# Linear attention and a gated FFN: state sums through ScalarE and GpSimd instead of identity matmuls

## The chip, the cores and the metric

The program runs on all eight cores of one Trainium2 chip. Each core has its own engines: TensorE (PE in the profile) multiplies matrices, VectorE (DVE), ScalarE (ACT) and GpSimd (POOL) work on elements, SyncE (SP) issues the transfers. Every core takes two sequences of 1024 tokens and all weights; the cores don't talk to each other. The metric is the time on the device of the slowest core, in microseconds (us), as the median of several runs.

## The reference, cut to what matters

Each sequence goes through a layer norm, a causal linear attention of 16 heads of width 16, a residual, a second layer norm, a gated FFN with a time shift, and a second residual. In the reference the attention reads:

```python
phi_q, phi_k = elu(q) + 1, elu(k) + 1             # by chunks of C tokens
KV = einsum('bnchk,bnchv->bnhkv', phi_k, vc)      # sums of one chunk
Ksum = phi_k.sum(axis=2)
S_prefix, z_prefix = exclusive cumsum over chunks of KV, Ksum
inter = einsum('bnchk,bnhkv->bnchv', phi_q, S_prefix)
attn = einsum('bnihk,bnjhk->bnhij', phi_q, phi_k) * mask
y = (inter + attn @ vc) / clip(z_inter + z_intra, 1e-6, None)
```

What matters here is the running state: a 16 x 16 matrix and a 16-vector for every head, the sum over all tokens of the sequence so far. The time at which the chunks are cut is free; the kernel takes chunks of 32 tokens.

## The kernel before, in words

The tokens go in macros of 256, eight on a core (0 to 7), four to a sequence. A macro has two tiles (t = 0, 1) of 128 tokens and a tile has four chunks; tiles are counted through as n = 2m + t, 0 to 15, and a sequence begins at n = 0 and n = 8. Every engine has its own instruction list, written out by hand as one loop over macros, and runs it strictly in order; semaphores join the engines. The order of the work is the order of these lists.

The stages of a macro i are interleaved with those of the two macros before it. TensorE in macro i does `queries(i)`, `attend(i-1, 0)`, the first FFN product of i-2, `attend(i-1, 1)`, `keys(i)`, `values(i)`, the turn (transpose) of y of i-1, the FFN gate, `turn_keys(i)`, the output projection of i-1, `scores(i, 0)`, `state_products(i, 0)`, `turn_x(i+1)`, the last FFN product of i-2, `turn_x2(i-1)`, `scores(i, 1)` and `state_products(i, 1)`.

`state_products` (L1067) makes the state sums of a tile in the PSUM tile `ps_kv` (in `bank_kv`), 128 partitions by 136: for each chunk the sum of all tokens of the tile up to and with this chunk. Sixteen products (L1081) make the tile's own sums. If the sequence did not begin with this tile, strips of the identity (L1087) then add the state that the tile before it left: a matmul of `ident` with the last chunk of `state`. `keep_state` (L698) on VectorE multiplies `ps_kv` by `pair_mask` into `state` (L706), which has a column slot for each of four head pairs, 128 by 544, zero outside the pair's own rows. `attend` (L1115) adds scores times values (L1133) and q times `state` (L1145) into `bank_y`; `normalise` (L712) divides on VectorE (`den`, `rden`, `yn`, L716 to L722). `attend(m, 1)` writes where `attend(m, 0)` wrote, so it waits for the `yn` of tile 0.

Around it stand, on VectorE: `rest_x` (L675), `rest_xk` (`xk_lo`, L780) and `rest_xr` (`xr_lo`, L788), which subtract a rounded tensor from its original so that each FP32 product runs as three products of rounded parts; `normal2` (`xn`, L753), which `turn_x2` waits for; `mix` (`xk`, `xr`, L771); and, once, `clear_pairs(1)` (L631), which zeroes the second buffer of `v_pair`. ScalarE takes products out of PSUM: `values_for_pairs` (L443) in 16 small copies a macro, `round_x` (L403), `round_xk` (`xk_hi`, L499), `raw` (L410, L411). GpSimd does little: `q_par` (L343), a power for each layer norm (`rstd`, L336), and all that it reads lies in SBUF.

## Time and profile before

| what | value |
|---|---|
| median of 3 runs (lowest, highest) | 175.2 us (174.9, 175.89) |
| the profiled execution's own time | 176.85 us |
| span of its slowest core (core 5) | 174.8 us |
| spans of all cores | 171.8 to 174.8 us |
| TensorE busy (PE) | 162.5 us, 93% |
| weight loads (PEld) | 145.4 us, 83% |
| VectorE busy | 140.8 us, 81% |
| ScalarE busy | 123.4 us, 71% |
| GpSimd busy | 32.3 us, 19% |
| chain that ended last | PE 73%, issue 9%, DVE 8%, DMA 5%, POOL 3% |

The span is the time from a core's first to its last instruction; the 2.05 us between it and the execution's own time lie around the program. The busy shares are means over a start, a steady part and an end with different limits. "Issue" is time in which an engine waited for nothing that the profile shows. In the rows below a bracket such as [0.60 <-PE bank_y L1145] says how long the engine had stood before the instruction and what it then waited for last.

### The profile page before, as it was taken

The numbers are of one execution on the slowest core, as the hardware profiler recorded it, in microseconds if no ns is written. First come the engines' busy times: TensorE is split into PE (matmuls) and PEld (weight loads), VectorE is DVE, ScalarE is ACT, GpSimd is POOL, SyncE is SP. The second block draws the span as 40 slices with busy tenths as digits, with TensorE's granted clock in tenths as the row PEclk, the third lists the DMA queues.
The fourth block names the chain that finished last, engine by engine and source line by source line (L and its number), as shares of the span: only waits on it lengthen the run. The fifth ranks groups of instructions, "written<-read, shape, count | busy, mean of one in ns | idle before, by whom it ended". The sixth has DMA issues, their size and how long they took to land.

```text
span 174.8 us, 7583 instructions; the slowest of 8 cores (171.8 to 174.8 us)
## 1 busy us (share of the span) xinstructions
PE 162.5 (93%) x3260; PEld 145.4 (83%) x3260; DVE 140.8 (81%) x381; ACT 123.4 (71%) x301; POOL 32.3 (19%) x38
## 2 busy tenths in 40 slices
PE   5689987898999999999999999999999999999892
PEld 5579876787899889988998899878998999767691
DVE  5557577798986998899889988898799976889863
ACT  8627999697469957897589866974699479724350
POOL 5104122301060105110421023100601040100200
PEclk9978999999999999999999999999999999999999
DMA  4791000001000000030003000300010001001011
GB/s 132 195 273 60 4 6 4 2 13 55 4 0 4 4 4 6 0 124 4 4 2 124 4 4 0 118 11 0 4 56 11 6 0 41 28 4 57 3 56 67
DMA packets 6849, 6.52 MB, mean 37 GB/s; under 512 B 928, under 2 KB 6816, under 8 KB 6816
## 3 DMA queue, kind: packets, MB, share of 16 engines
q1 hardware_dynamic: 6816, 6.03, 11.7%
q8 instruction: 26, 0.43, 1.0%
q14 instruction: 7, 0.06, 0.1%
HBM read 3.93 MB, written 2.10 MB: 35 GB/s over the span
## 4 chain that ended last, share of the span: by engine, by line
PE 73%; issue 9%; DVE 8%; DMA 5%; POOL 3%; SPq 1%; POOLq 0%; ACT 0%
PE bank L995 20%; PE bank L1004 12%; PE bank_scores L1109 6%; PE bank_y L1145 6%; PE bank_y L1133 5%; DMA w_nat<-in_L_attn_W_v_dram 5%; PE bank_kv L1081 4%; PE bank_y L1004 4%; PE bank L1174 3%; POOL rstd L336 2%; PE bank L1034 2%; PE bank L1064 1%; PE bank_kv L1087 1%; PE bank L1155 1%; DVE stats L646 1%
## 5 line engine op out<-in xcount | busy, mean ns | idle before, releaser
L443 ACT ACTIVATE v_pair<-bank 32x128 f32<-32x128 f32 x128 | 35.0, 274 | 2.9
L343 POOL TENSOR_TENSOR q_par<-phi_q,par_mask 128x1024 f32<-128x1024 f32 x8 | 15.1, 1894 | 66.6 <-DVE phi_q L683 66.6
L336 POOL TENSOR_TENSOR rstd<-ve,minus_half 128x2 f32<-128x2 f32 x15 | 12.6, 843 | 48.4 <-DVE ve L655 48.3
L436 ACT ACTIVATE v_state<-bank 32x512 f32<-32x512 f32 (+3 forms) x32 | 16.1, 576 | 0.1
L995 PE MATMUL bank<-xT_hi,w_hi 128*128 128x256 f32 x64 | 14.8, 314 | 0.6 <-DVE xT_lo L675 0.6
L1109 PE MATMUL bank_scores<-q_par,phi_k 32*32 32x64 f32 x1024 | 13.9, 222 | 0.1
L1109 PEld LDWEIGHTS bank_scores<-q_par,phi_k 32*32 32x32 f32 x1024 | 11.2, 103 | 2.8 <-issue 1.8
L995 PE MATMUL bank<-xT_lo,w_hi 128*128 128x256 f32 x64 | 13.4, 293 | 0.0
L693 DVE TENSOR_TENSOR probs<-bank_scores,causal 128x512 f32<-128x512 f32 x16 | 11.0, 689 | 3.0 <-PE bank_scores L1109 3.0
L995 PE MATMUL bank<-xT_hi,w_lo 128*128 128x256 f32 x64 | 13.3, 291 | 0.0
L995 PEld LDWEIGHTS bank<-xT_hi,w_hi 128*128 128x128 f32 x64 | 10.2, 198 | 2.7 <-issue 1.3
L1133 PE MATMUL bank_y<-v_pair,probs 128*32 128x68 f32 x480 | 10.2, 226 | 1.6 <-DVE yn L722 1.1
L706 DVE TENSOR_TENSOR state<-bank_kv,pair_mask 128x544 f32<-128x544 f32 x16 | 11.5, 717 | 0.3 <-PE bank_kv L1087 0.2
L471 ACT ACTIVATE relu_k<-bank 128x512 f32<-128x512 f32 x7 | 4.2, 598 | 10.4 <-PE bank L995 10.4
L1081 PE MATMUL bank_kv<-v_state,k_par 128*32 128x68 f32 x512 | 10.9, 224 | 0.1
L1133 PEld LDWEIGHTS bank_y<-v_pair,probs 128*32 128x32 f32 x480 | 7.8, 109 | 3.7 <-issue 1.5
L1145 PE MATMUL bank_y<-state,q_par 128*64 128x68 f32 x232 | 10.7, 230 | 0.0
L995 PEld LDWEIGHTS bank<-xT_hi,w_lo 128*128 128x128 f32 x64 | 10.5, 202 | 0.0
L995 PEld LDWEIGHTS bank<-xT_lo,w_hi 128*128 128x128 f32 x64 | 10.4, 200 | 0.0
L1145 PEld LDWEIGHTS bank_y<-state,q_par 128*64 128x64 f32 x232 | 8.4, 136 | 1.6
L1081 PEld LDWEIGHTS bank_kv<-v_state,k_par 128*32 128x32 f32 x512 | 8.2, 108 | 1.6 <-issue 0.2
L729 DVE TENSOR_TENSOR yT_lo<-bank,yT_hi 128x512 fp32r<-128x512 f32 x7 | 4.8, 692 | 4.7 <-ACT yT_hi L453 4.7
(195 smaller groups left out, 442.8 us busy)
## 6 DMA issues: line engine op xcount, KB each, us to landing
x_sb<-in_L_attn_x_dram SPq DMA_DIRECT2D x8, 256.0 KB, 4.7
out_dram<-out_sb SPq DMA_DIRECT2D x7, 256.0 KB, 2.2
w_nat<-in_L_attn_W_q_dram SPq DMA_DIRECT2D x1, 256.0 KB, 3.5
w_nat<-in_L_attn_W_k_dram SPq DMA_DIRECT2D x1, 256.0 KB, 7.0
w_nat<-in_L_attn_W_v_dram SPq DMA_DIRECT2D x1, 256.0 KB, 7.9
w_nat<-in_L_attn_W_o_dram SPq DMA_DIRECT2D x1, 256.0 KB, 8.5
w_nat<-in_L_ffn_W_r_dram SPq DMA_DIRECT2D x1, 256.0 KB, 8.7
w_nat<-in_L_ffn_W_k_dram SPq DMA_DIRECT2D x1, 256.0 KB, 8.9
```

Of the source, the lines that this page charges most:

```text
L336: g.tensor_tensor(out[:, :], ve[:, :], minus_half[:, :], ALU.pow).then_inc(signal, 1)
L343: g.tensor_tensor(q_par[:, m % 2].rearrange("p b g r q -> p (b g) r q"), phi_q[:, :, :].rearrange("p b (g q) -> p (b g) q", q=CHUNK).unsqu ...
L436: a.activation(v_state[rows, m % 2, :, c, :, 0:DH], heads[rows], ACT.Copy).then_inc(v_ready, 1)
L443: a.activation(v_pair[key_rows(slot, c), m % 2, c].rearrange("p t b r s w -> p (t b) r s w")[:, :, :, slot, 0:DH], pairs[c * CHUNK:(c + 1) ...
L693: v.tensor_tensor(probs[:, t].rearrange("p l h b r q -> p l (h b r) q"), bank_scores[:, :, t * half:(t + 1) * half].rearrange("p l (g q) - ...
L706: v.tensor_tensor(state[:, n % STATES].rearrange("p b c (g w) -> p (b c) g w", g=SLOTS), ps_kv.rearrange("p b (c w) -> p (b c) w", c=CHUNK ...
L995: last = mm(ps[:, m], w[:, n, c, m * P:(m + 1) * P], o[:, c], start=j == 0, stop=j == len(parts) - 1)
L1004: last = mm(ps[:, t], o[:, c, t * P:(t + 1) * P], w[:, n, c], start=j == 0, stop=j == len(parts) - 1)
L1081: last = mm(ps_kv[32 * g:32 * g + 32, blk], k_par[:, m % 2, par, t, at:at + 32], heads[:, blk, g, par], start=blk == 0 and par == 0, stop= ...
L1109: last = mm(bank_scores[key_rows(slot, c), low, at:at + 2 * CHUNK], phi_k[rows, blk, first:first + CHUNK], q_par[rows, m % 2, blk, t * CHU ...
L1133: mm(ps_y[n][rows, g:g + SLOTS], probs[:, t, c % 2, c // 2, blk, par], v_pair[:, m % 2, c, t, blk, par], start=half == 0 and blk == 0, sto ...
L1145: last = mm(ps_y[n][2 * low * CHUNK:2 * (low + 1) * CHUNK, g:g + SLOTS], q_par[:, m % 2, blk, t * CHUNKS + c].rearrange("p r q -> p (r q)" ...
```

## The change

The identity strips are gone: `state_products` leaves in PSUM only the tile's own sums and no longer waits for VectorE's `state`, but for ScalarE's copy. ScalarE copies the sums to `kv_raw` in SBUF (`copy_sums`). GpSimd adds the last chunk of the running state, or copies if the sequence begins (`run_state`), into `kv_run`. VectorE multiplies `kv_run` by the mask into `state` (`mask_state`), so this instruction now reads two tensors in SBUF. The last tile of all goes without ScalarE and GpSimd: VectorE adds out of PSUM and masks (`run_last_state`).

```diff
+            def run_state(n):
+                pool.wait_ge(kv_raw_ready, n + 1)
...
+                if n % SEQ_TILES == 0:
+                    g.tensor_copy(kv_run[:, n % 2], kv_raw[:, n % 2]).then_inc(kv_run_ready, 1)
+                else:
+                    g.tensor_tensor(kv_run[:, n % 2], kv_raw[:, n % 2], carried(n), ALU.add).then_inc(kv_run_ready, 1)
...
+            def copy_sums(n):
+                act.wait_ge(pe_kv, n + 1)
+                if n >= 2:
+                    act.wait_ge(kv_run_ready, n - 1)
+                a.activation(kv_raw[:, n % 2].rearrange("p b c w -> p b (c w)"), ps_kv, ACT.Copy)\
+                 .then_inc(kv_raw_ready, 1)
...
+            def mask_state(n):
+                dve.wait_ge(kv_run_ready, n + 1)
...
+                v.tensor_tensor(by_slot(n), wide(kv_run[:, n % 2]), slot_mask, ALU.mult).then_inc(state_ready, 1)
+            def run_last_state():
...
+                v.tensor_tensor(kv_run[:, n % 2], sums, carried(n), ALU.add).then_inc(kv_run_ready, 1)
...
                 if n >= 1:
-                    pe.wait_ge(state_ready, n)
+                    pe.wait_ge(kv_raw_ready, n)
...
-                if not fresh:
-                    before = state[:, (n - 1) % STATES, :, CHUNKS - 1]
-                    for g in range(SLOTS):
-                        last = mm(ps_kv[32 * g:32 * g + 32].rearrange("p b (c w) -> p b c w", c=CHUNKS),
-                                  ident[:, 32 * g:32 * g + 32],
-                                  before[:, :, g * VW:(g + 1) * VW].unsqueeze(2).to_broadcast([P, KB, CHUNKS, VW]),
-                                  start=False, stop=True, skip_group_check=True)
```

The calls stand like this in the lists. On ScalarE tile 0's copy follows the v_pair copies of the first two chunks, ahead of `round_x`; tile 1's copy opens the next macro, ahead of `raw` of the queries. On GpSimd tile 1's add opens the next macro and tile 0's add closes its own; `clear_keys(1)` no longer waits for the first masked scores. On VectorE tile 0's mask now stands behind `rest_x`, and tile 1's mask still opens the next macro.

The first place is VectorE from macro 0's masked scores to macro 1's first division; `state` is the mask, `v_pair` the clearing. Before:

```order
L693 TENSOR_TENSOR probs<-bank_scores,causal 128x512 [waits pe_scores]
L706 TENSOR_TENSOR state<-bank_kv,pair_mask 128x544 [waits masks_ready,pe_kv]
L693 TENSOR_TENSOR probs<-bank_scores,causal 128x512 [waits pe_scores]
L675 TENSOR_TENSOR xT_lo<-bank,xT_hi 128x512 [waits xT_hi_ready]
L706 TENSOR_TENSOR state<-bank_kv,pair_mask 128x544 [waits pe_kv]
L631 MEMSET v_pair 128x2176
L716 TENSOR_SCALAR den<-bank_y 128x16 [waits pe_y]
```

And VectorE at the same place in the changed kernel:

```order
L738 TENSOR_TENSOR probs<-bank_scores,causal 128x512 [waits pe_scores] x2
L720 TENSOR_TENSOR xT_lo<-bank,xT_hi 128x512 [waits xT_hi_ready]
L750 TENSOR_TENSOR state<-kv_run,pair_mask 128x544 [waits masks_ready,kv_run_ready]
L750 TENSOR_TENSOR state<-kv_run,pair_mask 128x544 [waits kv_run_ready]
L676 MEMSET v_pair 128x2176
L769 TENSOR_SCALAR den<-bank_y 128x16 [waits pe_y]
```

Tile 0's mask moved behind the rest of x, and the clearing still stands behind tile 1's mask, which now waits for GpSimd (kv_run_ready) and no longer for TensorE (pe_kv).

The second place is ScalarE at the same time, from macro 0's key copy to macro 1's queries; `v_pair` are the small copies of values, `kv_raw` the copies of sums. Before:

```order
L421 ACTIVATE k_par<-bank 128x16x16
L443 ACTIVATE v_pair<-bank 32x8x16 x8
L403 ACTIVATE xT_hi<-bank 128x512 [waits pe_v,pe_xT]
L443 ACTIVATE v_pair<-bank 32x8x16 x8
L410 ACTIVATE q_relu<-bank 128x512 [waits phi_q_ready,pe_q]
```

And ScalarE in the changed kernel:

```order
L455 ACTIVATE k_par<-bank 128x16x16
L485 ACTIVATE v_pair<-bank 32x8x16 x8
L465 ACTIVATE kv_raw<-bank_kv 128x136 [waits pe_kv]
L437 ACTIVATE xT_hi<-bank 128x512 [waits pe_v,pe_xT]
L485 ACTIVATE v_pair<-bank 32x8x16 x8
L465 ACTIVATE kv_raw<-bank_kv 128x136 [waits pe_kv]
L444 ACTIVATE q_relu<-bank 128x512 [waits phi_q_ready,pe_q]
```

Two copies are new; the second stands behind all sixteen small copies of macro 0.

The third place is VectorE at the start of macro 2, where a steady macro's order begins; `xk_lo` is the rest of xk. Before:

```order
L693 TENSOR_TENSOR probs<-bank_scores,causal 128x512 [waits pe_y,pe_scores]
L780 TENSOR_TENSOR xk_lo<-xk,xk_hi 128x512 [waits xk_hi_ready]
L706 TENSOR_TENSOR state<-bank_kv,pair_mask 128x544 [waits pe_y,pe_kv]
L716 TENSOR_SCALAR den<-bank_y 128x16 [waits pe_y]
L718 RECIPROCAL rden<-den 128x16 [waits den_ready]
```

And VectorE in the changed kernel:

```order
L738 TENSOR_TENSOR probs<-bank_scores,causal 128x512 [waits pe_y,pe_scores]
L833 TENSOR_TENSOR xk_lo<-xk,xk_hi 128x512 [waits xk_hi_ready]
L750 TENSOR_TENSOR state<-kv_run,pair_mask 128x544 [waits pe_y,kv_run_ready]
L769 TENSOR_SCALAR den<-bank_y 128x16 [waits pe_y]
L771 RECIPROCAL rden<-den 128x16 [waits den_ready]
```

The order is the same, but the mask waits for GpSimd, whose add waits for ScalarE's copy behind `xk_hi`.

## Rows read from the trace of the kernel before

**Rows 1.** Busy time by engine in one macro: stretch, length, PE, PEld, DVE, ACT, POOL.

```profile
61.30:79.66 18.36, 18.36 (x413) 16.68 (x404) 16.34 (x42) 14.16 (x37) 3.65 (x3) 1.00 0.10 32
```

**Rows 2.** The chain of waits, 57 to 98 us: start, length, what.

```profile
77.65 0.61 PE bank L1174 x4
...
79.66 0.23 PE bank_kv L1087 x8
...
95.98 0.66 PE bank L1174 x4
```

**Rows 3.** Waits: who waited for whom, us in total, times, longest.

```profile
PEld bank L1174 <- DVE xn L753: 2.3, 7, 0.7
```

**Rows 4.** Groups by line: busy us, mean ns of one, idle before.

```profile
L443 ACT ACTIVATE v_pair<-bank 32x128 f32<-32x128 f32 x128 | 35.0, 274 | 2.9
...
L693 DVE TENSOR_TENSOR probs<-bank_scores,causal 128x512 f32<-128x512 f32 x16 | 11.0, 689 | 3.0 <-PE bank_scores L1109 3.0
...
L1087 PE MATMUL bank_kv<-state,ident 128*32 128x136 f32 x112 | 5.8, 278 | 0.0
...
L780 DVE TENSOR_TENSOR xk_lo<-xk,xk_hi 128x512 fp32r<-128x512 f32 x6 | 4.2, 692 | 0.6
```

**Rows 5.** Timeline of ScalarE at the start: start, length, instruction.

```profile
23.90 2.37 ACT L443 ACTIVATE v_pair<-bank 32x128 f32<-32x128 f32 x8
```

**Rows 6.** Timeline of VectorE at the start of macro 1.

```profile
25.64 1.87 DVE L631 MEMSET v_pair<- 128x2176 f32 x1 [0.41 <-issue]
27.76 0.17 DVE L716 TENSOR_SCALAR den<-bank_y 128x16 f32<-128x16 f32 x1 [0.25 <-PE bank_y L1145]
```

**Rows 7.** Timeline of TensorE in macro 1.

```profile
28.82 0.68 PE L1133 MATMUL bank_y<-v_pair,probs 128*32 128x68 f32 x32 [1.10 <-DVE yn L722]
...
35.05 0.50 PE L1004 MATMUL bank_y<-w_hi,yT_hi 128*128 128x256 f32 x2 [0.59 <-DVE yT_lo L729]
...
40.91 0.66 PE L1174 MATMUL bank<-ident,xn 128*128 128x128 f32 x4 [0.52 <-DVE xn L753]
```

**Rows 8.** Timeline of VectorE at the start of macro 4.

```profile
81.59 0.69 DVE L780 TENSOR_TENSOR xk_lo<-xk,xk_hi 128x512 fp32r<-128x512 f32 x1
82.20 0.72 DVE L706 TENSOR_TENSOR state<-bank_kv,pair_mask 128x544 f32<-128x544 f32 x1
82.84 0.17 DVE L716 TENSOR_SCALAR den<-bank_y 128x16 f32<-128x16 f32 x1
...
83.33 0.42 DVE L722 TENSOR_TENSOR yn<-bank_y,rden 128x256 f32<-128x256 f32 x1
```

**Rows 9.** Timeline of ScalarE at the start of macro 4.

```profile
80.93 0.63 ACT L499 ACTIVATE xk_hi<-xk 128x512 fp32r<-128x512 f32 x1 [0.70 <-DVE xk L771]
```

**Rows 10.** Timeline of TensorE: the second attend in macro 4.

```profile
84.31 0.68 PE L1133 MATMUL bank_y<-v_pair,probs 128*32 128x68 f32 x32
```

**Rows 11.** Timeline of GpSimd in macro 4 and in macro 7.

```profile
87.81 1.07 POOL L336 TENSOR_TENSOR rstd<-ve,minus_half 128x2 f32<-128x2 f32 x1 [0.70 <-DVE ve L655]
94.46 0.69 POOL L336 TENSOR_TENSOR rstd<-ve,minus_half 128x2 f32<-128x2 f32 x1 [5.58 <-DVE ve L655]
...
140.74 1.89 POOL L343 TENSOR_TENSOR q_par<-phi_q,par_mask 128x1024 f32<-128x1024 f32 x1 [8.44 <-DVE phi_q L683]
```

**Rows 12.** Timeline of VectorE beside it: two of the six xr_lo.

```profile
87.64 0.69 DVE L788 TENSOR_TENSOR xr_lo<-xr,xr_hi 128x512 fp32r<-128x512 f32 x1
...
141.99 1.19 DVE L788 TENSOR_TENSOR xr_lo<-xr,xr_hi 128x512 fp32r<-128x512 f32 x1
```

**Rows 13.** Timeline of TensorE at the end: the last macro's first attend.

```profile
154.17 0.68 PE L1133 MATMUL bank_y<-v_pair,probs 128*32 128x68 f32 x32 [0.40 <-issue]
```

**Rows 14.** Timeline of VectorE at the end: den of that attend.

```profile
155.76 0.17 DVE L716 TENSOR_SCALAR den<-bank_y 128x16 f32<-128x16 f32 x1 [0.60 <-PE bank_y L1145]
```

**Rows 15.** Busy time early on; after POOL: granted clock, DMA share, GB/s.

```profile
8.00:10.00 2.00, 0.66 (x4) 0.42 (x4) 0.69 (x1) 0.94 (x2) 0.00 (x0) 1.00 0.98 261
...
12.00:14.00 2.00, 2.00 (x12) 2.00 (x11) 1.26 (x15) 0.64 (x2) 0.00 (x0) 0.50 0.87 270
```

More of the change, by code:

```diff
@@ L110, in build @@
         probs = sb("probs", [P, TILES, 2, CHUNKS // 2, KB, 2, CHUNK])
+        kv_raw = sb("kv_raw", [P, 2, KB, CHUNKS, VW])
+        kv_run = sb("kv_run", [P, 2, KB, CHUNKS, VW])
         state = sb("state", [P, STATES, KB, CHUNKS, SLOTS * VW])
@@ L263, in build @@
         q_par_ready = sem("q_par_ready")
+        kv_raw_ready = sem("kv_raw_ready")
+        kv_run_ready = sem("kv_run_ready")
         state_ready = sem("state_ready")
@@ L280, in live, with wide, by_slot, carried @@
             return 0 <= m < MACROS
+        def wide(compact):
+            flat = compact.rearrange("p b c w -> p (b c) w")
+            return flat.unsqueeze(2).to_broadcast([P, CHUNKS * KB, SLOTS, VW])
+        def by_slot(n):
+            return state[:, n % STATES].rearrange("p b c (g w) -> p (b c) g w", g=SLOTS)
+        slot_mask = pair_mask[:, :].unsqueeze(1).unsqueeze(3).to_broadcast([P, CHUNKS * KB, SLOTS, VW])
+        def carried(n):
+            last = kv_run[:, (n - 1) % 2, :, CHUNKS - 1]
+            return last.unsqueeze(2).to_broadcast([P, KB, CHUNKS, VW])
         block = ctx.enter_context(nc.Block())
@@ L358, in _ @@
             for i in range(MACROS):
+                if i >= 1:
+                    run_state(TILES * i - 1)
                 parity_q(i)
@@ L363, in _ @@
                     rstd(i - 1, ve2, rstd2, ve2_ready, rstd2_ready)
+                run_state(TILES * i)
                 if i == 0:
-                    pool.wait_ge(probs_ready, 1)
                     clear_keys(1)
@@ L557, in _ @@
             for i in range(MACROS):
+                if i >= 1:
+                    copy_sums(TILES * i - 1)
                 raw(i, ps_q, q_relu, q_exp, pe_q, phi_q_ready, q_raw_ready)
@@ L576, in _ @@
                 values_for_pairs(i, (0, 1))
+                copy_sums(TILES * i)
                 if i + 1 < MACROS:
@@ L705, in keep_state @@
                     dve.wait_ge(pe_y, n - 2)
-                v.tensor_tensor(state[:, n % STATES].rearrange("p b c (g w) -> p (b c) g w", g=SLOTS),
-                                ps_kv.rearrange("p b (c w) -> p (b c) w", c=CHUNKS).unsqueeze(2)
-                                .to_broadcast([P, CHUNKS * KB, SLOTS, VW]),
-                                pair_mask[:, :].unsqueeze(1).unsqueeze(3).to_broadcast([P, CHUNKS * KB, SLOTS, VW]),
-                                ALU.mult).then_inc(state_ready, 1)
+                v.tensor_tensor(by_slot(n), wide(kv_run[:, n % 2]), slot_mask, ALU.mult).then_inc(state_ready, 1)
+            def run_last_state():
+                n = TILES * LAST + 1
+                dve.wait_ge(pe_kv, n + 1)
+                dve.wait_ge(kv_run_ready, n)
+                dve.wait_ge(state_ready, n - 1)
+                sums = ps_kv.rearrange("p b (c w) -> p b c w", c=CHUNKS)
+                v.tensor_tensor(kv_run[:, n % 2], sums, carried(n), ALU.add).then_inc(kv_run_ready, 1)
+                dve.wait_ge(kv_run_ready, n + 1)
+                dve.wait_ge(pe_y, n - 2)
+                dve.wait_ge(state_ready, n)
+                v.tensor_tensor(by_slot(n), wide(kv_run[:, n % 2]), slot_mask, ALU.mult).then_inc(state_ready, 1)
             def normalise(m, t):
@@ L892, in _ @@
                 if i >= 1:
-                    keep_state(i - 1, 1)
+                    mask_state(TILES * i - 1)
                 if i == 1:
@@ L930, in _ @@
                     normal2(i - 1)
-                keep_state(i, 0)
                 if i == 0:
@@ L935, in _ @@
                     rest_x(i + 1)
+                mask_state(TILES * i)
                 if i >= 2:
@@ L939, in _ @@
                     mask_scores(LAST, 1)
-                    keep_state(LAST, 1)
+                    run_last_state()
                 if i >= 1:
@@ L1073, in state_products @@
                 if n >= 1:
-                    pe.wait_ge(state_ready, n)
+                    pe.wait_ge(kv_raw_ready, n)
                 heads = v_state[:, m % 2, t].rearrange("p c (b g r) w -> p b g r c w", b=KB, r=2)
-                fresh = n % SEQ_TILES == 0
                 for blk in range(KB):
@@ L1082, in state_products @@
                                       heads[:, blk, g, par], start=blk == 0 and par == 0,
-                                      stop=fresh and par == 1, skip_group_check=True)
-                if not fresh:
-                    before = state[:, (n - 1) % STATES, :, CHUNKS - 1]
-                    for g in range(SLOTS):
-                        last = mm(ps_kv[32 * g:32 * g + 32].rearrange("p b (c w) -> p b c w", c=CHUNKS),
-                                  ident[:, 32 * g:32 * g + 32],
-                                  before[:, :, g * VW:(g + 1) * VW].unsqueeze(2).to_broadcast([P, KB, CHUNKS, VW]),
-                                  start=False, stop=True, skip_group_check=True)
+                                      stop=par == 1, skip_group_check=True)
                 last.then_inc(pe_kv, 1)
```

7 lines of the change are left out of this document (4 added, 3 removed).

## The prediction, made before the changed kernel ran

> **What bounds the kernel now.** I read the stretches first: between 61.30 and 79.66 us, which is one macro (256 tokens), TensorE is busy all 18.36 us [rows 1]. A change can therefore pay in the steady part only if it takes work off TensorE or a wait off the chain around it. The chain of waits comes next: it runs through TensorE's own lines and holds the identity strips at 0.23 us a time [rows 2]. Taken alone this says that the 14 strip groups (every tile but the first of each of two sequences) cost 14 x 0.23 = 3.2 us. The groups by line give 278 ns for one strip matmul and 112 of them, eight to a tile [rows 4]; four column tiles run side by side, so 0.23 a tile stands.
>
> The list of waits says that not all of it is on the path. In all seven macros the load of weights for the turn of x2 waited for xn of VectorE, 2.3 us in sum [rows 3]. That chain starts when the output projection ends and goes through the residual, the statistics, GpSimd's power and xn, while TensorE does scores, sums, strips, the turn of x and the last FFN product. Both arrive together. The trace has even made the experiment: the macro that begins the second sequence has no strips in its first tile, and the turn of x2 still started 18.33 us after the one before (77.65 to 95.98) against the usual 18.36 [rows 1, 2]. So a strip of a macro's first tile is worth 0.03 us, and one of the second tile, behind which the queries follow at once, 0.23.
>
> **The change part by part.** Strips removed. First tiles (6 groups): nothing, the wait for xn takes their place. Second tiles: 8 groups; the one of macro 0 stands ahead of queries that wait for the rest of x, and the last stands ahead of an attend that waited 0.40 us anyway [rows 13]; both give nothing. Six are left, 6 x 0.23 = 1.4 us, if nothing else becomes late.
>
> ScalarE copies of 128x136, 15 times. The nearest rows are the 32x128 copies out of PSUM, 274 ns each, eight in 2.37 us, so 0.30 a step [rows 4, 5]. GpSimd's add (copy in a fresh tile) of 128x136, 15 times: bounds are 136/1024 of q_par's 1.89 us, 0.25, and the 0.69 of a power on two elements that ran alone [rows 11]; I take 0.35, nearer to the plain arithmetic. VectorE's mask has the old shape and now reads SBUF: 512 elements out of PSUM took 689 ns, of two SBUF tensors 692 [rows 4], so I keep its 0.72 us [rows 8] and a saving of nothing. The Trainium skill (VectorE: DVE Perf Modes, section on the TRN2 errata) puts the fixed cost at 58 cycles from SBUF and 120 from PSUM, which at 0.96 GHz would be an estimated 0.065 us less for each mask, and the forecast below would be 0.4 us lower. The two rows show no such gain. The last tile's extra add on VectorE (about 0.4 us with its wait) delays a mask and a shift ahead of a den that waited 0.60 us [rows 14]: nothing.
>
> The start is where it costs. At macro 1 VectorE's first instruction is the mask of tile 1, behind it stands the clearing of the second v_pair buffer (1.87 us), and behind that den, rden and yn of tile 0, for which TensorE waited 1.10 us already [rows 6, 7]. Before, this mask waited only for TensorE, so the clearing ran from 25.64 to 27.51 while TensorE worked. Now it waits for ScalarE's second copy of sums, which stands behind all 16 v_pair copies of macro 0. These end at 26.27 [rows 5]; the first copy of sums pushes them by 0.30, to 26.57. Then: copy from 26.60 to 26.88, GpSimd from 26.93 to 27.28 (it is idle), mask from 27.33, the clearing from 28.0 (0.64 a step, as from state to den in [rows 8]) to 29.87, den at 29.9. From den's start to TensorE's second attend is 1.06 (27.76 to 28.82) [rows 6, 7], of which 0.91 goes to yn's end (82.84 to 83.75 later on [rows 8]) and 0.15 to the step across. The second attend starts at 30.96 instead of 28.82, **2.14 us later**. Bounds: 2.04 with the add at 0.25; 2.9 with the add at 0.69 and with the 0.41 us of issue ahead of the clearing [rows 6], which I leave out since VectorE now stands waiting and can take in what comes next. Nothing later gives it back: keys, values, yT, the residual and xn all hang on this attend one after another. The move of tile 0's mask behind the rest of x, and the sums of tile 1 waiting for the copy instead of the mask, lie under that same stall; so do rest of x and queries, 0.3 later.
>
> The steady macros. At a macro's start the old mask followed xk_lo directly, 82.20, and yn ended at 83.75; TensorE's second attend started at 84.31 [rows 8, 10]. Now the copy follows xk_hi, which ends at 81.56 [rows 9]: 81.59 to 81.87, GpSimd would start at 81.92. But xk_lo of VectorE runs from 81.59 to 82.28, and the trace shows that GpSimd and a VectorE instruction with two SBUF inputs don't run together: the power that began 0.17 us into xr_lo took 1.07 us, ending 0.55 behind xr_lo, against 0.69 alone; and xr_lo itself, which began while q_par ran, took 1.19 instead of 0.69 [rows 11, 12]. The Trainium skill (GPSIMD Engine Reference, Specifications) says that GpSimd shares its SBUF interfaces with VectorE and contends with instructions of two SBUF inputs; by that rule the trace agrees. So the add ends between 0.2 and 0.6 behind xk_lo; at 0.35, 82.63, and the mask starts at 82.7, 0.5 late. Its waiters move alike: yn ends at 84.25, TensorE can start at 84.40. Without its strip TensorE would be there at 84.08. So 0.32 us of waiting replaces 0.23 of strips: **+0.09 us a macro**, six times, +0.5. Bounds: with no stall at all, -0.23 six times, -1.4; with the mask 0.7 late, +0.29, and with x2T pushed by the first tile's copy on ScalarE about as much, +1.7. What else stands behind the new waits has time: behind the copy on ScalarE the relu of the queries, whose phi_q VectorE takes up only after yn; behind the add on GpSimd q_par, which waits for that phi_q. No DMA moves; the stores wait for the output as before.
>
> **Sum.** +2.14 + 0.54 = +2.7 us. The profiled execution took 176.85 us (span 174.8 and 2.05 around it), the runs have a median of 175.2, 1.65 less; the change is the same for both: 179.55 of the first, 177.9 of the second.
>
> **The rivals.** (1) The steady strips pay: GpSimd's add slips in beside xk_lo, the mask is at most 0.15 late and TensorE doesn't wait. For it: yn had 0.56 us to spare; against it the 1.07 us power. 175.2 + 2.14 - 1.4 = 175.95. (2) Not slower: every strip pays, because TensorE's own queue and neither xn nor yn sets when it goes on. Place: each first tile; price 13 x 0.23 = 3.0 us off (the one at the end still hidden), which outweighs the start: 175.2 + 2.14 - 3.0 = 174.3. It decides from xn ending before the FFN product does. For it speaks the unbroken 18.36 us of TensorE and the strips on the chain; against it the seven waits and the macro without strips. (3) The stall at the start is partly given back: TensorE waited 0.59 us for the rest of y and 0.52 for xn in macro 1 too [rows 7], and if these waits, 1.1 in sum, hang on something that the stall does not move, they swallow that much: 175.2 + 2.14 - 1.1 + 0.54 = 176.8. Against it: both chains begin with TensorE's own turns of y, which follow the attend. (4) TensorE now stands for 2.9 us at the start (1.10 + 2.14, less the 0.3 by which the attend before it moves), and on some core its clock falls. On this core the granted clock was 0.50, its lower level, from 12 to 14 us, after a stretch with TensorE busy for a third of the time, and 12 matmuls filled those 2 us [rows 15]; at twice the clock they would need half. Three such us cost an estimated 1.5: 179.4.
>
> **How the numbers follow.** Forecast 0.56, rival 1 0.18, rival 2 0.07, rival 3 0.09, rival 4 0.10. What a measurement of this kernel can tell from no change is about 0.5%, 0.88 us, so slower is from 176.1 and faster below 174.3. Slower: all of the forecast, of 3 and 4, and half of rival 1, 0.84; same: the other half and half of rival 2, 0.12; faster 0.04. The forecast's own bounds are 175.2 + 2.04 - 0.4 = 176.8 (the add 0.2 behind xk_lo, yn at 84.10) and 175.2 + 2.9 + 1.7 = 179.8; the range takes in half of rival 1 below and leaves out the corner where every bound is worst: 176.0 to 179.5.
>
> **What would show it.** In the profile after: VectorE's clearing of v_pair starts near 28 us instead of 25.6 and TensorE's wait for yn ahead of the second attend grows from 1.1 to about 3 us; the turn of x2 waits longer for xn, by the 0.23 of the strips; the mask at a macro's start waits for GpSimd, whose add takes longer there than in the first tile's place; TensorE's second attend waits for yn in every macro. The forecast is wrong if the stall at the start is below 1 us, or if a macro gets shorter than 18.2 us.

## The result, and the profile of the changed kernel

The changed kernel took 181.08 us (median of four runs, 179.2 to 182.27) where the kernel before took 175.54 beside it: a ratio of 1.027 with a 95% interval of 1.014 to 1.039. A second set of runs gave 1.027 (1.020 to 1.034). Here and below the medians take in all runs, while the ratios are of means without the runs in which cores stood in a slower state, so that 181.08 over 175.54 comes out above 1.027. The forecast was 177.9 us, and its range ended at 179.5. The direction was right, and some 3 us of loss were missed.

The profiled execution took 182.27 us, with a span of 180.6 us on core 4, against 176.85 and 174.8 on core 5 before. Four points split both spans: the first and the second attend of macro 0, the turn of x2 of the first finished macro, and the last turn of x2 in the loop. The prediction had the second attend 2.14 us late in all, 0.3 of it ahead of the first attend.

| stretch, on the slowest core | before, core 5 | after, core 4 | difference | forecast |
|---|---|---|---|---|
| first attend of macro 0 begins at | 26.42 | 27.48 | +1.06 | +0.3 |
| from there to the second attend | 2.40 | 4.66 | +2.26 | +1.84 |
| from there to the turn of x2 | 12.09 | 13.69 | +1.60 | 0 |
| six macros, turn of x2 to turn of x2 | 110.57 | 111.70 | +1.13 | +0.54 |
| from there to TensorE's last matmul | 20.20 | 19.96 | -0.24 | 0 |

The sum is 5.81, and the span grew by 5.8. Of the first line only 0.17 is work of the change: from the turn of x ahead of it, the first attend comes 4.82 us later instead of 4.65 (4.81 and 4.65 on core 0). The rest goes with an early fall of TensorE's clock, which core 5 showed before [rows 15] and core 4 shows for longer after. Two stretches of core 4 after the change: stretch, length, PE, PEld, DVE, ACT and POOL with their instructions, granted clock, DMA share, GB/s.

```profile
10.00:12.00 2.00, 2.00 (x10) 2.00 (x11) 0.76 (x2) 0.60 (x1) 0.00 (x0) 0.50 0.92 265
12.00:14.00 2.00, 2.00 (x11) 2.00 (x11) 1.44 (x15) 0.34 (x1) 0.00 (x0) 0.50 0.66 211
```

In the profiles of all kernels here, every core whose first attend begins after 25 us shows such an early fall, and no other core does; what brings it about no run shows. On the other cores the second line is 4.64 to 4.66 after and 2.40 to 2.41 before, and the third 13.7 to 15.0 after and 12.06 to 12.09 before.

**The start.** The timeline of VectorE on core 4 after the change, from the mask of tile 1 on: start, length, instruction, and in brackets the idle time ahead of it with what ended it. It answers [rows 6].

```profile
28.22 0.72 DVE L750 TENSOR_TENSOR state<-kv_run,pair_mask 128x544 f32<-128x544 f32 x1 [1.92 <-POOL kv_run L380]
29.35 1.87 DVE L676 MEMSET v_pair<- 128x2176 f32 x1 [0.40 <-issue]
31.14 0.11 DVE L769 TENSOR_SCALAR den<-bank_y 128x16 f32<-128x16 f32 x1
...
31.57 0.42 DVE L775 TENSOR_TENSOR yn<-bank_y,rden 128x256 f32<-128x256 f32 x1
```

The mask waits 1.92 us for GpSimd, and the clearing, den and yn stand behind it, as forecast. The same view of ScalarE, GpSimd and TensorE shows what the mask waits for and who waits for yn; the last row answers the first of [rows 7].

```profile
27.36 0.28 ACT L465 ACTIVATE kv_raw<-bank_kv 128x136 f32<-128x136 f32 x1
...
27.73 0.46 POOL L380 TENSOR_TENSOR kv_run<-kv_raw,kv_run 128x136 f32<-128x136 f32 x1 [2.02 <-ACT kv_raw L465]
...
32.14 0.68 PE L1178 MATMUL bank_y<-v_pair,probs 128*32 128x68 f32 x32 [3.36 <-DVE yn L775]
```

TensorE stands for 3.36 us where it stood for 1.10. What follows was not in the sum. Busy time on core 4, in stretches of 2 us: stretch, length, PE, PEld, DVE, ACT and POOL with their instructions, granted clock, DMA share, GB/s.

```profile
30.00:32.00 2.00, 0.00 (x0) 0.00 (x0) 1.93 (x5) 2.00 (x4) 0.00 (x0) 1.00 0.00 0
32.00:34.00 2.00, 1.86 (x49) 1.66 (x50) 0.80 (x3) 0.08 (x1) 1.33 (x1) 0.76 0.03 8
34.00:36.00 2.00, 2.00 (x11) 2.00 (x11) 1.89 (x13) 0.00 (x0) 0.66 (x2) 0.50 0.00 0
36.00:38.00 2.00, 2.00 (x17) 2.00 (x17) 0.71 (x10) 1.09 (x2) 0.61 (x1) 0.89 0.00 0
```

The clock column falls to 0.50, the lower of the two levels, just as TensorE has work again: 11 matmuls fill the 2 us from 34. All eight cores show 0.50 somewhere between 28 and 36 us; before, all show 1.00 there. On cores 0 to 3 and 5 the level fell while TensorE still stood, and the turn of x2 came 14.6 to 15.0 us behind the second attend; on cores 4, 6 and 7 it fell after that attend had begun, and it was 13.7.

**The steady macros.** The timeline of core 4 from the end of macro 2 into macro 4. The rows of TensorE answer [rows 10] and, with its turn of x2, [rows 2]; those of VectorE and GpSimd answer [rows 8].

```profile
64.25 0.44 PE L1219 MATMUL bank<-ident,xn 128*128 128x128 f32 x2 [0.47 <-DVE xn L806]
...
81.87 1.02 DVE L806 TENSOR_SCALAR xn<-x,mv,rstd 128x256 f32<-128x256 f32 x2 [0.20 <-POOL rstd L356]
...
81.95 0.46 POOL L380 TENSOR_TENSOR kv_run<-kv_raw,kv_run 128x136 f32<-128x136 f32 x1
...
82.94 0.44 PE L1219 MATMUL bank<-ident,xn 128*128 128x128 f32 x2 [0.47 <-DVE xn L806]
...
87.28 0.65 POOL L380 TENSOR_TENSOR kv_run<-kv_raw,kv_run 128x136 f32<-128x136 f32 x1 [4.87 <-ACT kv_raw L465]
...
87.97 0.72 DVE L750 TENSOR_TENSOR state<-kv_run,pair_mask 128x544 f32<-128x544 f32 x1 [0.35 <-POOL kv_run L380]
...
89.67 0.68 PE L1178 MATMUL bank_y<-v_pair,probs 128*32 128x68 f32 x32 [0.22 <-DVE yn L775]
```

From turn to turn this macro takes 18.69 us (64.25 to 82.94) where an undisturbed one took 18.36. From the turn of x2 to the second attend it is 6.73 us against 6.70 (77.61, in the timeline, to 84.31 before): the strip of 0.23 is gone and a wait of 0.22 stands in its place. From the second attend to the next turn of x2 it is 11.96 against 11.69. There the new thing is the pair of xn. It takes 1.02 us with GpSimd's add beside it; in the kernel before, a pair took 0.74, as in this row of core 5.

```profile
76.81 0.74 DVE L753 TENSOR_SCALAR xn<-x,mv,rstd 128x256 f32<-128x256 f32 x2 [0.20 <-POOL rstd L336]
```

The waits of core 4 after the change say the same in sum; the first row answers [rows 3].

```profile
PEld bank L1219 <- DVE xn L806: 5.3, 7, 1.1
...
DVE state L750 <- POOL kv_run L380: 4.0, 7, 1.9
```

### The profile page after: what moved, and what is told of

It is laid out like the page before. It is cut to its first block and busy times, and to the rows that moved or that the text cites. A ratio compares the mean times of both kernels' runs of the same rounds, so it can differ in the third digit from the quotient of the medians.

```text
span 180.6 us, 7418 instructions; the slowest of 8 cores (176.8 to 180.6 us)
## 1 busy us (share of the span) xinstructions
PE 161.5 (89%) x3148; PEld 145.9 (81%) x3148; DVE 143.3 (79%) x382; ACT 126.0 (70%) x316; POOL 40.1 (22%) x53
## 5 line engine op out<-in xcount | busy, mean ns | idle before, releaser
L1048 PE MATMUL bank<-xT_hi,w_hi 128*128 128x256 f32 x64 | 15.8, 332 | 0.5 <-DVE xT_lo L720 0.5
L380 POOL TENSOR_TENSOR kv_run<-kv_raw,kv_run 128x136 f32<-128x136 f32 x13 | 7.1, 546 | 31.6 <-ACT kv_raw L465 31.0
L1048 PE MATMUL bank<-xT_lo,w_hi 128*128 128x256 f32 x64 | 14.1, 305 | 0.0
L1048 PE MATMUL bank<-xT_hi,w_lo 128*128 128x256 f32 x64 | 14.1, 305 | 0.0
L750 DVE TENSOR_TENSOR state<-kv_run,pair_mask 128x544 f32<-128x544 f32 x15 | 10.8, 717 | 4.0 <-POOL kv_run L380 4.0
L1154 PE MATMUL bank_scores<-q_par,phi_k 32*32 32x64 f32 x1024 | 13.7, 222 | 0.0
L1048 PEld LDWEIGHTS bank<-xT_hi,w_hi 128*128 128x128 f32 x64 | 11.1, 214 | 1.9 <-DVE xT_lo L720 0.7
L444 ACT ACTIVATE k_relu<-bank 128x512 f32<-128x512 f32 x8 | 4.8, 600 | 10.7 <-PE bank L1048 10.7
L1048 PEld LDWEIGHTS bank<-xT_lo,w_hi 128*128 128x128 f32 x64 | 11.2, 215 | 0.0
L1048 PEld LDWEIGHTS bank<-xT_hi,w_lo 128*128 128x128 f32 x64 | 11.2, 215 | 0.0
```

Of the source, the lines that this page charges most:

```text
L380: g.tensor_tensor(kv_run[:, n % 2], kv_raw[:, n % 2], carried(n), ALU.add).then_inc(kv_run_ready, 1)
L750: v.tensor_tensor(by_slot(n), wide(kv_run[:, n % 2]), slot_mask, ALU.mult).then_inc(state_ready, 1)
L1048: last = mm(ps[:, m], w[:, n, c, m * P:(m + 1) * P], o[:, c], start=j == 0, stop=j == len(parts) - 1)
L1154: last = mm(bank_scores[key_rows(slot, c), low, at:at + 2 * CHUNK], phi_k[rows, blk, first:first + CHUNK], q_par[rows, m % 2, blk, t * CHU ...
```

## The experiments

My theory after the traces had four parts: (a) the clearing behind the late mask stalls TensorE at the start; (b) the stall lets its clock fall; (c) GpSimd's add of a first tile stretches the xn pair; (d) the mask ahead of den uses up the gain of the second-tile strips. The main rivals were that the clock falls for a reason of its own, and that a loss removed in a macro comes back behind another wait.

| kernel | median us | ratio to before, 95% interval |
|---|---|---|
| changed kernel, second set | 180.97 | 1.027 (1.020 to 1.034) |
| clearing first | 175.76 | 1.000 (0.996 to 1.004) |
| filler matmuls in the stall | 177.66 | 1.014 (1.005 to 1.023) |
| before, with an extra clearing | 179.54 | 1.022 (1.017 to 1.028) |
| add behind xn | 179.49 | 1.019 (1.013 to 1.026) |
| mask behind yn | 178.84 | 1.019 (1.013 to 1.025) |
| before, no first-tile strips | 174.99 | 0.997 (0.994 to 1.000) |
| before, no second-tile strips | 173.02 | 0.986 (0.981 to 0.991) |
| three edits together | 173.89 | 0.989 (0.984 to 0.994) |
| three edits, strips as load | 175.39 | 0.996 (0.992 to 0.999) |

**Clearing first.**

```diff
+                if i == 1:
+                    clear_pairs(1)
                 if i >= 1:
                     mask_state(TILES * i - 1)
-                if i == 1:
-                    clear_pairs(1)
```

> At macro 1 VectorE clears the second v_pair buffer ahead of the mask of tile 1, not behind it; all else as in the changed kernel. My theory (the start: a stall behind the late mask, and behind the stall a fall of TensorE's clock): the clearing is back near 26 us, TensorE's step from the first attend of macro 0 to the second is 2.4 to 2.6 us again (2.40 before, 4.65 in the changed kernel), the clock stays at 1.00 from 28 to 36 us, and the second attend is followed by the turn of x2 of macro 0 after 12.1 us instead of 13.7 to 15. In sum 3.7 to 4.9 us less than the changed kernel, about 176.7 us; what is then left over the kernel before is the 0.33 us of each steady macro. Rival A (the clock falls for a reason of its own, for instance the order of the scores and sums): the step is 2.5 again but 1.6 to 2.9 us stay lost behind it, about 178.8 us. Rival B (the loss lies in the steady macros, and the start is given back later): within 1 us of the changed kernel.

The timeline of core 4 at macro 1: VectorE's clearing, mask and den, then TensorE's second attend.

```profile
22.78 1.87 DVE L676 MEMSET v_pair<- 128x2176 f32 x1 [0.40 <-issue]
24.56 0.66 DVE L750 TENSOR_TENSOR state<-kv_run,pair_mask 128x544 f32<-128x544 f32 x1
25.14 0.16 DVE L769 TENSOR_SCALAR den<-bank_y 128x16 f32<-128x16 f32 x1
...
26.20 0.62 PE L1178 MATMUL bank_y<-v_pair,probs 128*32 128x68 f32 x28 [1.34 <-DVE yn L775]
```

The mask no longer holds anything up, and the wait for yn is 1.34 us. The step between the two attends is 2.64 us, the turn of x2 follows the second attend after 12.2, and the clock is 1.00 from 24 to 36 us on every core. The kernel is 5.2 us faster than the changed one (180.97 to 175.76, in two sets), for two lines put the other way round. Both losses at the start hang on this order, and rivals A (the clock falls for a reason of its own) and B (the steady macros) fall. What I had not forecast is that the time is that of the kernel before, although each steady macro is still up to 0.33 longer; the kernels with strips left out and with strips as load are about that.

**Filler in the stall.** Two calls of the kernel's own warm-up, 24 matmuls, put between the two attends.

```diff
+                if i == 1:
+                    keep_warm(ps_k)
+                    keep_warm(ps_k)
                 if i >= 1:
                     attend(i - 1, 1)
```

> The changed kernel, and at macro 1 TensorE multiplies 24 times into a PSUM tile that nobody reads, between the first and the second attend of macro 0, where it stands waiting for yn (about 2.9 us of matmuls in a gap of 4.65). The late mask and the clearing behind it stay as they are. My theory (the clock falls because TensorE stood idle): the step from attend to attend stays at 4.6 to 4.8 us, and the granted clock stays 1.00 from 28 to 36 us on every core, so that the turn of x2 of macro 0 comes 12.1 us behind the second attend instead of 13.7 to 15: 1.6 to 2.9 us less than the changed kernel, near 178.7 us. Rival A (the clock falls for another reason than the idle time, or the 13.7 to 15 us are a wait of another engine): nothing comes back, near 181 us.

TensorE's timeline on core 4 ends the filler and still waits for yn; below it the busy time from 32 to 36 us, to be held against the rows of after.

```profile
27.56 0.40 PE L1048 MATMUL bank<-w_hi,w_lo 128*128 128x256 f32 x2
28.24 0.68 PE L1178 MATMUL bank_y<-v_pair,probs 128*32 128x68 f32 x32 [0.29 <-DVE yn L775]
```

```profile
32.00:34.00 2.00, 1.68 (x13) 1.21 (x12) 1.27 (x9) 1.21 (x3) 0.44 (x1) 1.00 0.00 0
34.00:36.00 2.00, 1.56 (x12) 1.47 (x12) 2.00 (x5) 2.00 (x7) 0.00 (x0) 1.00 0.04 12
```

The attends stay 4.65 us apart, so the stall is all there, and yet the clock never leaves 1.00 and the turn of x2 comes 12.18 us behind the second attend. That gives back 3.3 us of time (180.97 to 177.66), by work whose result nobody reads. So the clock falls because TensorE stands idle, and the fall is a loss beside the stall.

**The stall without the change.** In the kernel before, VectorE clears an unused buffer ahead of the real one.

```diff
+        spare = sb("spare", [P, CHUNKS * TILES * KB * 2 * SLOTS * VW])
...
                 if i == 1:
+                    v.memset(spare[:, :], 0.0)
                     clear_pairs(1)
```

> The kernel before, and at macro 1 VectorE clears an unused buffer of the same size (1.87 us) ahead of the second v_pair buffer; strips, masks and all else are as before. It makes the stall of the changed kernel without the change. My theory (a stall of some 3 us is enough to make TensorE's clock fall): the step from the first attend of macro 0 to the second goes from 2.40 to 4.3 us, the clock falls to 0.50 somewhere between 28 and 36 us on every core, the turn of x2 of macro 0 follows the second attend after 13.5 to 15 us instead of 12.1, and the time rises by 1.9 and another 1.6 to 2.9, to 179.3 to 180.5 us. Rival (the clock falls because of what the changed kernel does around the stall): the clock stays at 1.00 and the time rises by 1.9 alone, to 177.6 us.

TensorE's second attend on core 4, and the busy time behind it.

```profile
27.84 0.97 PE L1135 MATMUL bank_y<-v_pair,probs 128*32 128x68 f32 x25 [2.98 <-DVE yn L723]
```

```profile
28.00:30.00 2.00, 2.00 (x48) 1.70 (x43) 0.30 (x1) 0.07 (x1) 1.62 (x1) 0.50 0.00 0
30.00:32.00 2.00, 2.00 (x11) 1.99 (x10) 1.75 (x8) 0.00 (x0) 0.27 (x1) 0.50 0.00 0
32.00:34.00 2.00, 2.00 (x11) 2.00 (x11) 0.78 (x13) 1.02 (x2) 0.69 (x1) 0.50 0.00 0
```

A stall of 2.98 us brings every core's clock down, with the strips and masks as they were: seven cores show 0.50 over a stretch of 2 us, and core 7, where the fall lies across two stretches, means of 0.59 and 0.56. The turn of x2 follows after 13.5 us (core 0) to 14.9 (core 6). An added 1.88 us of standing costs about 4 us of time (175.56 to 179.54).

**Add behind xn.**

```diff
                 if n >= 2:
                     pool.wait_ge(state_ready, n - 1)
+                if n >= 2 and n % TILES == 0:
+                    pool.wait_ge(xn2_ready, n)
```

> The changed kernel, but GpSimd's add for the first tile of a macro (from macro 1 on) waits until VectorE has finished the second xn of that macro; the add for the second tile is where it was. My theory (the add runs beside the xn pair and stretches it): the xn pair goes from 1.02 us back to 0.74, the turn of x2 starts 0.27 us earlier in each macro, and a macro takes 18.42 instead of 18.69 us, four or five macros' worth: 1.1 to 1.6 us less than the changed kernel, near 179.5 us. Rival C (xn is stretched by something else, such as the later start of VectorE's row or the rest of x beside it, or the mask that now comes later takes the 0.27 itself): xn stays at 1.02 or the turn of x2 stays where it is, and the time stays within 0.5 us of the changed kernel.

The timeline of core 4 from the end of macro 3 into macro 4: the xn pair, the add behind it, the turn of x2, and then the second tile's mask and the second attend.

```profile
77.98 0.74 DVE L808 TENSOR_SCALAR xn<-x,mv,rstd 128x256 f32<-128x256 f32 x2 [0.20 <-POOL rstd L356]
...
78.78 0.66 PE L1221 MATMUL bank<-ident,xn 128*128 128x128 f32 x4 [0.20 <-DVE xn L808]
...
78.89 0.45 POOL L382 TENSOR_TENSOR kv_run<-kv_raw,kv_run 128x136 f32<-128x136 f32 x1 [0.95 <-DVE xn L808]
...
83.94 0.72 DVE L752 TENSOR_TENSOR state<-kv_run,pair_mask 128x544 f32<-128x544 f32 x1 [0.34 <-POOL kv_run L382]
...
85.65 0.68 PE L1180 MATMUL bank_y<-v_pair,probs 128*32 128x68 f32 x32 [0.30 <-DVE yn L777]
```

xn is back at 0.74 and the step from second attend to turn of x2 went from 11.96 to 11.70: the add was what stretched it. But two of the six macros take 18.14 and 18.41 us and four still 18.54 to 18.58, since from the turn of x2 to the second attend it is now 6.87 us instead of 6.73. So rival C is half right: VectorE's mask of the first tile follows the later add, the shift behind it starts 1.83 us after the turn of x2 instead of 1.70, and the wait for yn grows from 0.22 to 0.30. The time fell by 1.5 us (180.97 to 179.49, in two sets); the macros account for 0.9 of it (110.79 against 111.70 in sum), and the second attend of macro 0 was followed by the turn of x2 after 13.5 us in this execution, at the low end of what the fallen clock costs. The interval of the ratio overlaps that of the changed kernel, for this kernel and for the next; it is the macros in the traces that show the gain.

**Mask behind yn**, from macro 2 on.

```diff
-                if i >= 1:
+                if i == 1:
                     mask_state(TILES * i - 1)
...
                 if i >= 1:
                     normalise(i - 1, 0)
+                if i >= 2:
+                    mask_state(TILES * i - 1)
```

> The changed kernel, but from macro 2 on VectorE masks the second tile's state behind den, rden and yn of the first tile and not ahead of them; macro 1, with the stall at the start, is left as it is. My theory (the mask waits for GpSimd's add, and den and yn stand behind the mask): yn ends 0.7 to 1.4 us earlier, TensorE's second attend does not wait for it, and the removed strips pay their 0.23 us: a macro takes 18.45 instead of 18.69 us, 1.0 to 1.5 us less in sum, near 179.7 us. Rival D (something else behind the second attend sets the time, such as the xn chain, so that an earlier attend gains nothing): the wait for yn is gone and the wait of the turn of x2 for xn grows by the same 0.2 us; the time stays as it is.

The timeline of core 4 from the end of macro 3 into macro 4: xn and the add still side by side, then den and the second attend.

```profile
78.14 1.01 DVE L806 TENSOR_SCALAR xn<-x,mv,rstd 128x256 f32<-128x256 f32 x2 [0.20 <-POOL rstd L356]
...
84.17 0.17 DVE L769 TENSOR_SCALAR den<-bank_y 128x16 f32<-128x16 f32 x1 [0.27 <-PE bank_y L1191]
...
85.67 0.68 PE L1179 MATMUL bank_y<-v_pair,probs 128*32 128x68 f32 x32
```

The attend no longer waits for yn; den itself waits for TensorE. A macro takes 18.39 us instead of 18.69; the 0.30 are a little more than the strip's 0.23, and rival D falls.

**Strips left out of the kernel before**, of the first tiles in one kernel, of the second in another. These two kernels don't carry the state into the tiles named.

```diff
-                fresh = n % SEQ_TILES == 0
+                fresh = n % TILES == 0
```

```diff
-                fresh = n % SEQ_TILES == 0
+                fresh = n % SEQ_TILES == 0 or n % TILES == 1
```

> The kernel before, with the identity strips of each macro's first tile left out and nothing else changed (the state is then not carried into those tiles: work left out). The prediction's step (the turn of x2 waits for xn anyway): a macro stays at 18.33 to 18.37 us on the cores that show no wait for issue, and the wait for xn grows by 0.23. Rival (every strip pays): 18.13 us a macro, 1.4 us less in all. Third theory (TensorE's instruction supply: in the kernel before some cores lose 0.4 to 1.1 us in a macro with no other wait than issue, at the strips or the scores, which no core of the changed kernel shows): the spacing of the undisturbed cores stays, but the slow macros of single cores get rarer or go, and the median falls by up to 1 us with them.

> The kernel before, with the identity strips of each macro's second tile left out and nothing else changed (the state is then not carried into those tiles: work left out). The prediction's step (the queries follow these strips at once, VectorE's mask comes in time): a macro takes 18.13 us instead of 18.36, six times, 1.4 us less in all, near 174.3 us. Rival (the xn chain or another wait takes it all up): 18.36 us a macro, no change. Third theory (instruction supply, as told for the kernel without first-tile strips): single cores lose their extra 0.4 to 1.1 us too, and the median falls by more than 1.4.

Without first-tile strips an undisturbed macro takes 18.35 us, as before, and this row of core 4's waits, beside the 2.3 of [rows 3], shows where the strips' time went.

```profile
PEld bank L1174 <- DVE xn L753: 3.8, 7, 1.0
```

Without second-tile strips the macros of all eight cores take 18.12 to 18.15 us, 0.23 less each, as forecast; one alone, on core 5, takes 18.34. But the time fell by 2.5 us, not by the 1.4 of six macros. The difference fits the third theory of these expectations. In the kernel before, single cores lose time between the turn of x2 and the queries, as in this row of core 1, from the trace of before:

```profile
78.37 0.43 PE L1087 MATMUL bank_kv<-state,ident 128*32 128x136 f32 x5 [0.73 <-issue]
```

That core's macro took 19.50 us, and six of the eight cores show at least one macro of over 18.7, where 18.36 is usual. In the kernels without second-tile strips no macro is more than 0.21 longer than on the other cores. With the first-tile strips alone left out they are there still (19.11 and 18.95 on core 4).

The trace of before shows more of this than the expectations ask. It records the transfers, 16 KB each, by which the core gets its instructions. On core 1 one of them starts between 75.5 and 77 us (transfers, MB, share):

```profile
q8 instruction: 1, 0.02, 5.8%
```

It landed at 76.93, and the strips went on at 78.37. In macros 4 to 6 there are nine losses of over 0.2 us, on six cores, and they stand at three matmuls only: the same strip on cores 1, 2 and 6, the same one of the scores on cores 1, 3, 5, 6 and 7, a state product on core 6. In all nine TensorE went on 1.2 to 1.5 us after such a transfer had landed. On the cores without a loss the transfer had landed 1.25 to 2.4 us ahead of the same matmul. So the lost time fits a wait for instructions that came late. No run moved these transfers alone.

**The three edits together.** Mask behind yn in all macros, so that the clearing stands first at macro 1, and the add behind xn.

```diff
-                if i >= 1:
-                    mask_state(TILES * i - 1)
                 if i == 1:
                     clear_pairs(1)
...
                 if i >= 1:
                     normalise(i - 1, 0)
+                    mask_state(TILES * i - 1)
...
+                if n >= 2 and n % TILES == 0:
+                    pool.wait_ge(xn2_ready, n)
```

> The changed kernel with three edits of order: in every macro from the second on VectorE masks the second tile's state behind den, rden and yn of the first tile (so at macro 1 the clearing of v_pair stands first), and GpSimd's add of a first tile waits for the second xn. If the losses of the changed kernel are the four that the runs so far show (late clearing, fallen clock, late mask ahead of den, add beside xn) and they are independent, each is gone: the step from the first attend of macro 0 to the second is 2.40 us or a little less, the clock stays at 1.00 from 28 to 36 us, a macro takes 18.39 - 0.27 = 18.12 us where the one before the change took 18.36, and the median is about 172.7 us (175.76 of the kernel with the clearing first, less 0.57 for each of five macros and 0.2 at the start). If the two edits of the steady macros share one gain (the time is then set by another chain, such as the next macro's keys), a macro takes 18.25 to 18.4 us and the median is 173.5 to 175.

Core 4 from the end of macro 3 into macro 4: the xn pair, the add behind it, the turn of x2, and the second attend.

```profile
74.15 0.74 DVE L808 TENSOR_SCALAR xn<-x,mv,rstd 128x256 f32<-128x256 f32 x2 [0.20 <-POOL rstd L356]
...
74.94 0.66 PE L1220 MATMUL bank<-ident,xn 128*128 128x128 f32 x4 [0.20 <-DVE xn L808]
...
75.06 0.45 POOL L382 TENSOR_TENSOR kv_run<-kv_raw,kv_run 128x136 f32<-128x136 f32 x1 [0.94 <-DVE xn L808]
...
81.45 0.68 PE L1179 MATMUL bank_y<-v_pair,probs 128*32 128x68 f32 x32
```

The second attend waits for nothing, the attends of macro 0 stand 2.40 us apart, the clock is 1.00 where it fell, and a macro takes 18.10 to 18.20 us on every core. At 173.89 us this kernel beats both, by 1.1% and 3.9%. The median is 1.2 above the 172.7 that I expected. In the profiled execution the two cores whose first attend came late (25.65 and 25.28 on cores 0 and 1 against 23.5 to 24.2 on the others) set the span; they are the two whose clock fell early.

**The strips as load only.**

```diff
+                if m >= 1:
+                    for g in range(SLOTS):
+                        mm(ps_q[32 * g:32 * g + 32, 0, 0:P], ident[:, 32 * g:32 * g + 32], ident[:, :],
+                           start=True, stop=True, skip_group_check=True)
                 by_feature(ps_q, WQ, xT_hi, xT_lo).then_inc(pe_q, 1)
```

> The kernel of the three edits, with four matmuls of 32x128 at the start of each macro's queries (from the second macro on), of the identity into the PSUM tile that the queries overwrite: TensorE has the short instructions of the second-tile strips again at their place, and nothing depends on them. Question: why single cores of the kernel before lose 0.2 to 1.2 us with no other wait than issue in the stretch of scores, state products and strips ahead of the queries, and no core of the kernels without second-tile strips does. If it is the number of short instructions in that stretch, the lost time comes back: a macro takes 18.35 us on most cores and 0.2 to 1.2 us more on some, and the time rises by 1.2 for the strips and by 0.5 to 1 more for the slow macros, from 173.9 to about 175.5 us. If it is the operands of the strips (the state that VectorE has just written, the running PSUM sums) the macros are all alike at 18.35 to 18.4 us and the time is about 175 us.

Core 4's timeline, at the queries of one macro and the state products of the next.

```profile
96.56 0.39 PE L1049 MATMUL bank<-xT_hi,w_hi 128*128 128x256 f32 x1 [0.76 <-issue]
...
114.89 0.31 PE L1138 MATMUL bank_kv<-v_state,k_par 128*32 128x68 f32 x4 [0.27 <-issue]
```

The matmuls depend on nothing that the strips depended on, and the lost time is back, on cores 4 (19.36 and 18.92) and 5 (18.80); all other macros take 18.32 to 18.39. The operands are thus not the cause; the added instructions are, be it as short ones or because they shift those behind them in the list, which no run parts. Here too TensorE went on 1.3 to 1.5 us after an instruction transfer had landed, in all three. The time is 1.5 us above that of the three edits, of which the macros' 0.16 to 0.23 explain about 1.1. Why the transfers come late on some cores only, no run shows.

**The changed kernel once more.**

> The changed kernel once more, beside the kernel before on this chip, for a narrower interval: 1.02 to 1.035 of the kernel before. The start stall of 2.25 us and the fall of the clock to 0.50 between 28 and 38 us stand on every core again, and the macros take 18.4 to 18.7 us.

It came out so: 1.027, 4.65 us between the attends and 0.50 on all eight cores.

## Why the prediction was right or wrong

- **The stall at the start: right, a little too small.** The change brought the second attend 2.43 us later (0.17 ahead of the first attend, 2.26 behind it) against 2.14 (0.3 and 1.84), along the chain that was named (second copy of sums, add, mask, clearing, den, yn). The add took 0.46 us, not 0.35, and the 0.40 of issue ahead of the clearing, which was left out, stayed.
- **What the stall does to the clock: the step that failed most.** The sum carried the stall and nothing behind it; the fall stood as rival 4, with a chance of 0.10 and 1.5 us. It happened on every core, and cost 1.6 us on some and up to 2.9 on others behind the second attend, the more where it fell during the stall. The evidence was in [rows 15], where the clock was 0.50 after a slack stretch; the prediction read it as something that "on some core" may happen. The slowest of eight cores counts, so the price to take was the upper one. The Trainium skill (TensorE: Matmul & The Clock Gate, Part 1) calls the lower level the default that activity lifts; by that rule the three runs at the start agree: idle and 0.50, filled and 1.00, idle by other means and 0.50.
- **First-tile strips worth nothing: right, shown by the kernel without them** (18.35 us a macro, the wait for xn at 3.8 instead of 2.3). In the timeline the macro without strips, from which the prediction read 18.33 us, took 18.37 (77.61 to 95.98): no gain at all.
- **The first tile's add costed at nothing: wrong.** The prediction followed the queue behind the add, but not what runs beside it. It had the mechanism, GpSimd and VectorE slowing each other, and used it only for xk_lo. In the first tile's place the add lies beside xn, which is on the path: 0.74 became 1.02, and the turn of x2 came 0.27 us later. The kernel with the add behind xn shows it.
- **Second-tile strips, net +0.09: right in kind, a little too dear.** 0.22 us of waiting for yn replaced 0.23 of strips, +0.03 net. Rival 1 (the strips pay) fell, and the kernel with the mask behind yn shows that they would pay in another order.
- **The sum over the macros** was 0.54 against 1.54 on undisturbed cores (111.70 after, six times 18.36 before). The missing part is the xn pair, 0.27 in each of the five macros in which GpSimd adds beside it; that is more than the 1.00, as the second-tile strips cost less than forecast.
- **The end: right**, VectorE's last add of 0.30 us delayed nothing; the stretch was 0.24 shorter than on core 5 before, but cores 2 and 3 had 19.95 and 19.96 there already.
- **Not seen at all:** the strips cost more than their 0.23 on cores where TensorE lost time behind late instructions. [Rows 2] stood for core 5, which had one such macro (18.79) in a stretch that the prediction did not read. The changed kernel shows no such loss, which fits the tie of the kernel with the clearing first with the one before. Over all runs beside it, the fastest core of an execution went from 171.3 to 173.1 us (medians), the slowest only from 173.7 to 174.0.
- Rival 2 (every strip pays) falls with the strip experiments; rival 3 (later waits give the stall back) with the kernel with filler, where the full 2.25 us stay.
- **In sum** the loss was 5.5 us and not 2.7. Of the 2.8 that were missed the fallen clock is 1.6 to 2.9, by core, the macros 1.0 on undisturbed cores and the second attend 0.3; the time that single cores no longer lose behind late instructions works the other way.

## What to carry to other kernels

When a wait is added to an instruction, look at what its engine does next that needs no wait, and put that first: here a clearing of 1.87 us was worth over 5. Price a new stall of the bounding engine twice, once for its length and once for the clock behind it, on the slowest core. And for work handed to an idle engine, ask not only who waits for it but which instruction of the path runs beside it.

## What the runs showed of the hardware

- A stall of 2.98 us was enough to bring TensorE's clock down on all eight cores, one of 1.34 (clearing first) left it at 1.00. On some cores the level fell during the stall, on others only after the work had come back (core 4 after: 1.00 from 30 to 32, 0.50 from 34 to 36).
- GpSimd's add of 136 elements takes 0.46 us alone (at the start), 0.45 beside xT_lo, which reads PSUM and one SBUF tensor, 0.46 beside xn and 0.65 beside xk_lo, which reads two SBUF tensors. The xn pair, which reads one tensor and two columns, takes 1.02 instead of 0.74 beside it.
- TensorE can lose time where it waits for no data: 0.2 to 1.2 us in a stretch with 64 matmuls of 32x64, 32 of 128x68 and 8 of 128x136, ending 1.2 to 1.5 us after an instruction transfer of 16 KB had landed. The Trainium skill (Runtime: NRT & Kernel Launch, section on instruction fetch mechanics) says that instructions are fetched in blocks and that this is mostly hidden. The trace shows the blocks, and on these cores they fit what TensorE stood for; that rests on the times at which they landed, not on a run.
